# Reordering the attention turns of an audio tower kernel on ScalarE, VectorE and TensorE

### What is the reference?

```python
h = _L0_tok_ref(x, L0_tok_kernel)                       # conv + gated scan, 748 rows left
h = h + _L0_attn_ref(_layernorm(h))                     # softmax(n n^T) n * n, per sequence
h = h + _L0_ffn_ref(_layernorm(h), ...)
h = h + _L1_attn_ref(_layernorm(h), L1_attn_W, L1_attn_b)   # qkv, 8 heads of 16, over the 8 sequences
h = h + _L1_ffn_ref(_layernorm(h), ...)
# _L1_attn_ref: scores = q k^T / 4; zero scores masked; softmax; times v
# _L1_ffn_ref:
logits = xf @ Wg + bg
probs = softmax(logits); pmax = max(probs); routes = argmax(probs)
xs = xf * pmax[:, None]
y = relu(xs @ W1[e] + b1[e]) @ W2[e] + b2[e]            # e = routes of the token
return out_tok[argsort(routes)]
```

### What was edited?

On ScalarE the head exponential of each turn is called earlier, ahead of the key and value copies of the next tile (and ahead of the h2 rows from turn 2 on); in turn 0 it stands one step earlier still, with the first half's norm behind it. The second half's norm and its transpose are called at another step. On VectorE `sums`, `moments_h1`, `route`, `route_weight` and `softmax_out` change places. TensorE's calls follow. The normalized rows of the last tile get a buffer of their own (over part of `nT_all`), and the gates of the last tile use score banks 0 and 1. The last turn's tail is reordered on all three. The amount of arithmetic is the same.

```diff
             def gate_bank(k):
-                return s_ps[0] if k == POS else g_ps
+                return s_ps[k - SHARED] if k >= SHARED else g_ps
+            def n3_of_tile(i):
+                return n3_last if i == POS - 1 else n3
+            def early_half(i):
+                return {0: 2, 1: 3}.get(i)
...
# ScalarE, turn loop
-                            if (j, l) == (i + 1, SEQS - 1):
+                            if i >= 1 and (j, l) == (i + 1, SEQS - 1):
                                 n2_of(i + 1, 0)
-                            if (j, l) == (i + 2, 0):
+                            if j == i + 2 and l == 0:
+                                if i == 0:
+                                    head_exp(0)
+                                    n2_of(1, 0)
                                 copy_t("q", i + 1, 0)
...
-                            if (j, l) == (i + 2, 1):
-                                h2_of(i + 1, 0)
+                            if j == i + 2 and l == 1:
+                                if i < 2:
+                                    h2_of(i + 1, 0)
+                                if i >= 1:
+                                    head_exp(i)
+                                if i >= 2:
+                                    h2_of(i + 1, 0)
                                 keep_keys_values(i + 1, 0)
-                                head_exp(i)
...
+                            if j == i + 2 and l == 2:
+                                n2_of(i + 1, 1)
+                            if j == i + 2 and l == early_half(i):
+                                copy_t("q", i + 1, 1)
+                        if i == 0:
+                            keep_keys_values(1, 1)
                         copy_pv(*turn[-1])
+                        if i in (2, 3):
+                            copy_t("q", i + 1, 1)
                         if i == last - 1:
                             copy_t("q", i + 1, 0)
                             n3_of(i - 2, i - 2, ALL_L)
                             h2_of(i + 1, 0)
+                            head_exp(i)
                             keep_keys_values(i + 1, 0)
                             copy_t("g", i - 2, 0)
                             copy_t("g", i - 2, 1)
-                            head_exp(i)
-                        n2_of(i + 1, 1)
-                        copy_t("q", i + 1, 1)
+                            n2_of(i + 1, 1)
+                            copy_t("q", i + 1, 1)
+                        if i >= 1:
+                            keep_keys_values(i + 1, 1)
                         if i >= 2:
                             gate_exp(*parts3(i - 2)[0])
-                        keep_keys_values(i + 1, 1)
# ScalarE, tail, now: expert_rows(2); n3(3); copies; head_exp(5); h2(5,1); gate_exp(3);
# expert_rows(3); n3(4); copies; n3(5, own); copy; n3(5, pool); gate_exp(4); copy;
# expert_rows(4); gate_exp(5, own), (5, pool); expert_rows(5, own), (5, pool)
# VectorE, turn loop
                         own_scores(i, 1)
                         if i == 0:
                             moments_h1(1, 0)
+                        else:
+                            moments_h3(i - 1, *parts3(i - 1)[0])
+                        pool_scores(i, 0)
+                        if 0 < i < last:
+                            sums(i + 1, 1)
+                        pool_scores(i, 1)
+                        if i == 0:
+                            sums(1, 1)
+                        softmax_in(i)
+                        if 0 < i < last:
+                            moments_h1(i + 1, 1)
                         if i == last:
                             route(i - 2, *parts3(i - 2)[0])
-                        if i >= 1:
-                            moments_h3(i - 1, *parts3(i - 1)[0])
+                        softmax_out(i)
+                        if i == 0:
+                            moments_h1(1, 1)
                         if i == last:
                             route_weight(i - 2, *parts3(i - 2)[0])
-                        pool_scores(i, 0)
-                        if i < last:
-                            sums(i + 1, 1)
-                        pool_scores(i, 1)
-                        softmax_in(i)
-                        if i < last:
-                            moments_h1(i + 1, 1)
-                        softmax_out(i)
                         own_values(i, 1)
-                        if i >= 2:
-                            gated = i - 1 if i == last else i - 2
-                            route(gated, *parts3(gated)[0])
                         own_values(i, 0)
-                        if i >= 2:
-                            route_weight(gated, *parts3(gated)[0])
                         third_residual(i)
                         if i == last:
                             moments_h3(i, *parts3(i)[0])
                         if i + 2 < POS:
                             sums(i + 2, 0)
+                        if 2 <= i < last:
+                            route(i - 2, *parts3(i - 2)[0])
                         pool_values(i, 0)
+                        if 2 <= i < last:
+                            route_weight(i - 2, *parts3(i - 2)[0])
                         pool_values(i, 1)
                     last_residual(last)
-                    moments_h3(last, *parts3(last)[1])
-                    for k, ls in parts3(last):
-                        route(last, k, ls)
-                        route_weight(last, k, ls)
+                    (k0, own_half), (k1, pool_half) = parts3(last)
+                    moments_h3(last, k1, pool_half)
+                    route(last - 1, *parts3(last - 1)[0])
+                    route(last, k0, own_half)
+                    route_weight(last - 1, *parts3(last - 1)[0])
+                    route(last, k1, pool_half)
+                    route_weight(last, k0, own_half)
+                    route_weight(last, k1, pool_half)
# TensorE, turn loop
+                            if j == i + 2 and l == early_half(i):
+                                transpose_n2(i + 1, 1)
+                        if i == 0:
+                            project(1, 1)
                         pv(*turn[-1])
...
-                        transpose_n2(i + 1, 1)
-                        project(i + 1, 1)
+                        if i >= 2:
+                            transpose_n2(i + 1, 1)
+                        if i >= 1:
+                            project(i + 1, 1)
```

More of the change, by code:

```diff
@@ L305, in build @@
             t_order += [("g", i, g) for i in (POS - 2, POS - 1) for g in range(2)]
+            SHARED = POS - 1
             def gate_bank(k):
-                return s_ps[0] if k == POS else g_ps
+                return s_ps[k - SHARED] if k >= SHARED else g_ps
+            n3_last = nT_all[:].rearrange("p s t -> p (s t)")[:, 0:SEQS * D].rearrange(
+                "p (l d) -> p l d", d=D)
+            def n3_of_tile(i):
+                return n3_last if i == POS - 1 else n3
+            def early_half(i):
+                return {0: 2, 1: 3}.get(i)
             def s_turn(*what):
@@ L633, in n3_of @@
                         act.wait_ge(bias3_ready, k + 1)
-                        if i >= 1:
+                        if 1 <= i < POS - 1:
                             act.wait_ge(t_done, t_turn("g", i - 1, 1) + 1)
                             act.wait_ge(xs_ready, done3(i - 1))
-                        apply(n3, h3[i % 2], bias3[i % 2], rstd3[i % 2], n3_ready, ls, done)
+                        apply(n3_of_tile(i), h3[i % 2], bias3[i % 2], rstd3[i % 2], n3_ready, ls, done)
                     def head_exp(i):
@@ L674, in expert_rows @@
                         for l in range(ls.start, ls.stop):
-                            last = act.activation(h_all[:, i, l, :], n3[:, l, :], ACT.Copy,
+                            last = act.activation(h_all[:, i, l, :], n3_of_tile(i)[:, l, :], ACT.Copy,
                                                   scale=pmax[:, l:l + 1])
@@ L739, in _ @@
                             copy_t("g", i - 2, 1)
-                            head_exp(i)
-                        n2_of(i + 1, 1)
-                        copy_t("q", i + 1, 1)
+                            n2_of(i + 1, 1)
+                            copy_t("q", i + 1, 1)
+                        if i >= 1:
+                            keep_keys_values(i + 1, 1)
                         if i >= 2:
                             gate_exp(*parts3(i - 2)[0])
-                        keep_keys_values(i + 1, 1)
                     expert_rows(last - 3, last - 3, ALL_L)
[L747 to L755, removed]
+                    n3_of(last - 2, last - 2, ALL_L)
+                    copy_t("g", last - 2, 0)
+                    copy_t("g", last - 2, 1)
+                    head_exp(last)
+                    h2_of(last, 1)
+                    gate_exp(*parts3(last - 2)[0])
+                    expert_rows(last - 2, last - 2, ALL_L)
+                    n3_of(last - 1, last - 1, ALL_L)
+                    copy_t("g", last - 1, 0)
```

(17 more changed lines are left out.)

### What does the profiler show before the change?

One profiled execution on the slowest core, in us unless ns is written; L12 is line 12 of the kernel. 1 busy time (PEld: TensorE's weight loads), 2 busy tenths in 40 slices (PEclk: granted clock), 3 DMA queues, 4 the chain that ended last, 5 costly groups with the idle time before them and its releaser, 6 DMA issues. The chain is left out here.

```text
span 560.2 us, 10443 instructions
## 1 busy us (share of the span) xinstructions
PE 428.5 (77%) x3106; PEld 397.0 (71%) x3106; DVE 411.6 (73%) x870; ACT 315.2 (56%) x765; POOL 323.8 (58%) x361
## 2 busy tenths in 40 slices
PE   4979999899968967979949935434042599999995
PEld 3969989898867867878949824233032499999994
DVE  6688776472648998997997998997948455655554
ACT  3446675766746736657847825625233276666661
POOL 3645752133677989999689688663515677750000
PEclk9989999999989979979969977655555599999998
DMA  5100160000000010010020020020039356775552
GB/s 153 29 28 29 48 198 1 2 0 2 1 1 0 2 39 1 2 38 0 2 76 0 1 76 1 1 75 0 0 108 251 105 155 195 216 211 163 165 177 87
DMA packets 37316, 36.96 MB, mean 66 GB/s; under 512 B 7228, under 2 KB 26844, under 8 KB 37132
## 3 DMA queue, kind: packets, MB, share of 16 engines
q1 hardware_dynamic: 35612, 32.82, 19.8%
q0 software_dynamic: 1504, 3.08, 2.2%
q10 hardware_dynamic: 144, 0.38, 0.2%
HBM read 27.00 MB, written 9.27 MB: 65 GB/s over the span
## 5 line engine op out<-in xcount | busy, mean ns | idle before, releaser
L1193 PE MATMUL scores_ps<-nT_all 128*128 128x128 f32 x576 | 77.0, 287 | 1.9 <-ACT expo L595 1.6
L1202 PE MATMUL pv_ps<-n_aug,expo 128*128 128x129 f32 x576 | 75.5, 282 | 1.9 <-ACT pv_sb L604 1.8
L1193 PEld LDWEIGHTS scores_ps<-nT_all 128*128 128x128 f32 x576 | 73.8, 203 | 4.0 <-ACT expo L595 1.8
L1202 PEld LDWEIGHTS pv_ps<-n_aug,expo 128*128 128x128 f32 x576 | 71.3, 199 | 3.0 <-issue 3.0
L471 POOL TENSOR_TENSOR pool_products<-queries_keys 128x1024 f32<-128x1024 f32 x24 | 56.2, 2362 | 12.7 <-ACT values L663 8.1
L481 POOL TENSOR_TENSOR pool_products<-pool_probs,values 128x1024 f32<-128x1024 f32 x24 | 55.5, 2345 | 9.7 <-DVE pool_probs L975 9.7
L1541 PE MATMUL y_ps<-w_now,hidden_T 128*128 128x128 f32 x432 | 59.5, 281 | 1.3 <-DVE y_bias L1712 0.9
L1531 PE MATMUL hT_ps<-xT_sorted,w_now 128*128 x432 | 58.5, 280 | 0.9 <-ACT w_now L1590 0.9
L595 ACT ACTIVATE expo<-scores_ps,shift_col 128x384 f32<-128x384 f32 x96 | 52.7, 574 | 8.1 <-PE scores_ps L1193 5.8
L1492 POOL DMA_INDIRECT h_all<-expert_rows,source x47 | 47.2, 1004 | 17.3 <-issue 9.3
L1541 PEld LDWEIGHTS y_ps<-w_now,hidden_T 128*128 128x128 f32 x432 | 52.3, 191 | 4.6 <-issue 3.3
(11 more groups left out here) (223 smaller groups left out, 1066.5 us busy)
## 6 DMA issues: line engine op xcount, KB each, us to landing
w_now<-w SPq DMA_DIRECT2D x54, 256.0 KB
expert_rows<-h_all SPq DMA_DIRECT2D x6, 512.0 KB, 4.6
out<-y SPq DMA_DIRECT2D x46, 64.0 KB
x_in<-xT SPq DMA_DIRECT2D x7, 375.0 KB, 2.9
h_rows<-h SPq DMA_DIRECT2D x5, 512.0 KB, 3.3
w_sb<-w SPq DMA_DIRECT2D x1, 2048.0 KB, 8.3
h_all<-expert_rows,source POOLq DMA_INDIRECT x47
tokw_sb<-tok_w SPq DMA_DIRECT2D x3, 192.0 KB, 4.4
```

The costliest lines, as they stand in the source:

```text
L1193: last = pe.matmul(bank[:, m * P:(m + 1) * P], nT_all[:, l, at:at + P], nT_all[:, l, j * P:(j + 1) * P], start=True, stop=True)
L1202: last = pe.matmul(pv_ps[:, 0:D + 1], expo[l % 2][:, m, :], n_aug[:, l, m, :], start=(m == 0), stop=(m == POS - 1))
```

### How fast was the old version?

| | before |
|---|---|
| time, median of 3 runs | 562.2 us (559.22 to 562.49) |
| time of the profiled execution | 561.97 us |
| its span | 560.2 us |
| busy over the span | TensorE 77%, VectorE 73%, GpSimd 58%, ScalarE 56% |
| VectorE busy, 173 to 400 us | 207.25 of 227 us |
| VectorE / ScalarE / GpSimd busy, 220 to 240 us | 19.72 / 11.78 / 18.62 us |
| attention turns (first to last head exponential) | 173.9 to 386.0 us |
| last expert rows written | 421 us |

### What did the forecast say?

VectorE's chain was taken to bound the attention turns. Gains 9 + 2.2 + 3.3 + 1.8 less 1.3 made 15 us; 4 us off left 11 us, so 551 us, range 545 to 559.

### What happened to the run time?

Change in run time: -1.6%.

The changed kernel takes 552.5 us (median of 4 runs, 551.82 to 553.48), against 561.72 us for the kernel before (559.22 to 562.49). The ratio is 0.984, with a 95% interval of 0.981 to 0.987: 9 us or 1.6% faster, within 1.3 to 1.9%.

A forecast was written before the change was run, and what follows sets the result against it.

The forecast's parts named there:

- the bound for the changed kernel outside turn 0: Attention turns, 173 to 400 us: VectorE, busy 207.3 of 227 us, was said to set the end.
- a wait taken from VectorE passes almost whole to the end: Attention turns: time saved on VectorE's chain should pass almost whole to the expert phase behind it.
- 9 of the 11.9 us of head exponential waits are gained: Attention turns: VectorE waits 11.9 us for six head exponentials; calling them earlier on ScalarE was to gain 9 us.
- the way to become slower: ScalarE stands at head exponential, TensorE starves, late projections hold VectorE 3 us in five turns: 566 us; slower by over 1%: 0.05.
- The gate waits go too, 2.2 us: Attention turns: VectorE's two gate waits, 2.2 us, vanish because routing moves behind the third residual.
- Turn 0 gives 3.3 us: Turn 0: the 2.3 us pool reduction fills the wait for attention sums, whose copy comes some 1 us sooner.
- the 1 us of the prediction: Turn 0: last copy of the attention sums comes some 1 us sooner, since four norm operations move behind it.
- The last turn gives 1.8 us, the tail costs 1.3 us: Tile 4's routing moves into the tail's idle time, gaining 1.8 us; both halves' expert rows after last routing cost 1.3 us.
- 4 us off for GpSimd and late projections: Attention turns: an estimated 4 us deducted because an earlier VectorE will meet busy GpSimd or late projections.

### Why was the prediction right, and where its steps missed?

The prediction said 551 us, 11 us faster; 552.5 us was measured, 9 us faster. The direction was right, and so was the bound for the changed kernel outside turn 0: from the start of turn 1 to the last residual VectorE waits only 3.7 of 203.5 us, and the expert phase behind kept its length (138.2 and 138.7 us). What did not hold is that a wait taken from VectorE passes almost whole to the end. The total came near because steps that missed cancelled, which is luck.

**The main cause.** Two moves carry the gain in turns 1 to 4, and most of it only together: ScalarE's early head exponential, and VectorE's routing put behind the third residual (with ScalarE's gate exponential behind the key and value copies). On the kernel before, the first alone gave a ratio of 1.001, the second alone 0.9975, both 0.9885, which is 6.5 of the 9 us. The four turns together took 171.2 us before, 173.5 and 168.1 us with one of the two, 164.1 us with both. The reordered last turn is the other part: with it alone undone, the changed kernel lost 4.2 us. The third part, turn 0, brought none: with its old order back the kernel was no slower, 550.3 us. 6.5 + 4.2 us, less the 2.2 us of turn 0, come to 8.5 us, and each of these sizes has an error of 1 to 2 us.

**"9 of the 11.9 us of head exponential waits are gained."** This step failed as a term of its own. The waits did shrink, from 11.9 to 0.6 us. But on the old kernel the move of turns 1 to 4 alone took their four waits away (7.1 us) and the time stayed at 563.1 us, since VectorE's waits for the gates rose from 2.2 to 11.1 us. In turn 2 of that kernel ScalarE, which runs in order, stood 2.48 us at the exponential; the score banks were emptied late for a TensorE that had come sooner, and it idled 3.62 us. Behind that it had a granted clock of 0.55, against 1.00 before, and the gate came 2.9 us later than before, while VectorE was there 2.9 us sooner. That is the mechanism I had named as the way to become slower, and it was active, only that VectorE was held mainly at the gate and not at the projections. With the exponentials of turns 1 to 4 alone put back, the changed kernel lost 2.1 and 2.4 us in two sets of runs. The Trainium skill, Perfetto Trace Analysis, in the section Tensor Engine Instruction (MATMUL, LD_WEIGHTS), says that the execution queues of ScalarE, VectorE and GpSimd are strictly first in, first out; the trace agrees, as no key copy passed the waiting exponential.

**"The gate waits go too, 2.2 us."** The size was that of the old trace, but the worth of the move was mis-sized. With the exponential early, the late routing is worth 7.1 us (1.001 against 0.9885, times 562 us), as it lets the gate be late without anybody waiting. Adding the two waits of a profile valued each move against the old schedule, where the other had not been made.

**"Turn 0 gives 3.3 us", and its share of the head exponentials.** Neither came. The wait that was to shrink, 7.9 us at the last attention sums of tile 1, did go whole. Their last copy came 5.5 us sooner (160.02 against 165.56 us), not the 1 us of the prediction, because before the change it stood behind a norm that itself waited for GpSimd, as ScalarE's timeline before shows:

```profile
163.08 1.65 ACT L615 ACTIVATE n_work<-h,shift_n,scale_n 128x128 f32<-128x128 f32 x4 [5.39 <-POOL shift_n L449]
```

VectorE's third residual was 8.3 us early, then it waited 9.29 us for the attention sums of tile 2. I took the whole stretch as bound by VectorE. In turn 0 it is TensorE and ScalarE: with that reciprocal moved behind the pool reductions, turn 1 started 3.3 us earlier and took 3.8 us longer. The new order even costs TensorE something there. ScalarE waits 3.19 us at the exponential, with the norm of tile 1 behind it, and TensorE's idle time ahead of that norm's transposes is 5.69 us, against 4.73 us before; it starts 0.9 us later (165.67 against 164.78 us). Between 164 and 172 us it also had a granted clock of 0.57, against 0.79 before, and its projections start at 171.5 us, before at 169.5 us. But that second part can't be laid to the order. With turn 0 alone put back, the clock of that stretch was 0.63 and turn 0 took 47.87 us; with the last turn alone put back, so with the new turn 0, the clock was 0.72 and the projections started at 169.8 us.

**"The last turn gives 1.8 us, the tail costs 1.3 us"**, beside the exponential's 2.5 us. This was right in mechanism and 1.4 us too small. The turn lost 4.94 us: the wait of 2.54 us, which routing of tile 3 now fills, the 1.8 us of routing moved out, and about 0.5 us of its weights. It was worth more than the old profile could show. With the faster turns 1 to 4 and the old last turn, that turn takes 46.1 us, not 44.4 us, as VectorE, which comes to it sooner, waits 1.8 us for the gate of tile 3. The tail grew by 0.53 us only. I had charged the second half's expert rows in full, 1.3 us, but the norm of that half and its gate now start without standing behind a gate exponential, so the idle time ahead of the last routing fell from 4.93 to 3.00 us.

**"4 us off for GpSimd and late projections."** The rows gave no size for this allowance. New waits did come, but mostly other ones. GpSimd's products cost VectorE 1.1 us more than before in the turns (2.3 against 1.2 us), the gate exponential 1.8 us in turn 2; the rest was the loss of turn 0.

### What carries over to other kernels?

A wait in the profile is priced against the schedule that it stands in: before adding up waits that a reorder removes, ask for each which operation is next in that in-order queue and what the delayed ones behind it feed. Moving a wait from one engine to another pays only if the consumers of everything behind it move back as well; test a reorder in parts and in pairs, since here 0 and 1.4 us made 6.5 us. And find the bounding engine turn by turn: a first turn may be bound by another engine than the steady ones, and the engine's fixed points (start of each turn) show it at once where a table of waits doesn't.

### What did the runs show of the hardware that was not expected?

TensorE's granted clock differed between traces at the same place of the same order of work, and moved the time by more than some of the edits. The length of the idle time ahead did not decide it. Behind 5.69 us of idle time in turn 0, the twelve matmuls of one weighted sum took 2.53 us in the changed kernel and 1.50 us in the one with the old last turn. Behind 4.73 us they took 1.50 us in the kernel before and 2.48 us in the one with the old turn 0. In turn 2 the same pair of projections took 1.49 us or 0.81 us in kernels whose work up to there had the same order, and with it a wait of 1.8 us of VectorE came or went. The clock is at one of two levels, 1.2 and 2.4 GHz, and a window between them, such as the 0.72, is a mixture of both. The Trainium skill, TensorE: Matmul & The Clock Gate, in the section What's actually happening, says that the throttled state is the default and activity releases it. The low clock behind the idle time of turn 0 agrees with that (0.57 between 164 and 172 us).

One traced run can mislead: the kernel with the late head exponential had 560.35 us in its first run, the traced one, and 554.3 to 556.7 us in the eight others, all from the same code. The sum of its turns 1 to 4 was 170.7 us there, and 167.1 us in the second trace.
